# Four source slots, the output bias in the MLP half, turned blocks in runs of 1 KB, and two of four loads issued by GpSimd

## The diff under test

The source blocks rotate over four slots, and the load of block i + 2 waits for the residual sum of block i - 2. The residual sum adds the source itself; the output bias is added by GpSimd to x after it has come back from DRAM, in the MLP half. The two 128-column halves of a turned block are interleaved, so that each of the four loads moves runs of 1 KB and not 512 B; the transpose is done in two instructions for that. Of the four loads of the turned x2, GpSimd issues two, on a semaphore of its own. In the MLP step the addition of the second output tile is done ahead of the last low part of u. The loops of the attention half are written out. The diff, without declarations and the calls that only lose an argument:

```diff
@@ -28,6 +28,7 @@
 HD = D // HEADS
 HC = P // HD
 Q = 32
+RING = 4
 VW = P + 2
 KW = P + HC
 LN_EPS = 1e-5
@@ -126,8 +127,7 @@
-            src_sb = sb(ph, "src_sb", [P, 2, T, D])
-            srcb = sb(ph, "srcb", [P, 2, T, D])
+            src_sb = sb(ph, "src_sb", [P, RING, T, D])
@@ -244,20 +245,20 @@
         def blocks_of(source, result):
-            return nc.vector.transpose(result.rearrange("p (b t r) -> p t b r", b=D // Q, t=T),
-                                       source[:].rearrange("p t (b s) -> p t b s", s=Q))
+            for c in range(C):
+                last = nc.vector.transpose(result.rearrange("p (j c t r) -> p c t j r", c=C, t=T, r=Q)[:, c],
+                                           source[:, :, c * P:(c + 1) * P].rearrange("p t (j s) -> p t j s", s=Q))
+            return last
         def turned_quadrant(turned, dram, j):
-            return (turned[j * Q:(j + 1) * Q].rearrange("p a b -> p (a b)").rearrange("p (c q n) -> p c q n", c=C,
-                                                                                    q=P // Q),
-                    dram.rearrange("(q s) (c j n) -> j s c q n", s=Q, c=C, j=P // Q)[j])
+            return (turned[j * Q:(j + 1) * Q].rearrange("p a b -> p (a b)").rearrange("p (q n) -> p q n", q=P // Q),
+                    dram.rearrange("(q s) (j n) -> j s q n", s=Q, j=P // Q)[j])
         def by_token(turned, c):
-            return turned[:].rearrange("p a b -> p (a b)")[:, c * N:(c + 1) * N].rearrange(
-                "p (q t r) -> p t q r", t=T, r=Q)
+            return turned[:].rearrange("p a b -> p (a b)").rearrange("p (q c t r) -> p c t q r", c=C, t=T, r=Q)[:, c]
         def in_order(part):
@@ -290,12 +291,14 @@
                 dve.wait_ge(levels[n], 4 * j + 4)
                 nc.vector.tensor_scalar(veps[n][:], var[:], LN_EPS, None, ALU.add).then_inc(moments_done[n], 1)
-        def scale(pool, n, j):
+        def scale(pool, n, j, between=None):
             if exists(j, 1):
                 pool.wait_ge(norm_done[n], T * j)
             pool.wait_ge(moments_done[n], 2 * j + 2)
             nc.gpsimd.tensor_tensor(rstd[n][:], veps[n][:], half4[:], ALU.pow).then_inc(scale_done[n], 1)
+            if between:
+                between()
             pool.wait_ge(scale_done[n], 2 * j + 1)
             nc.gpsimd.tensor_tensor(nmr[n][:], nmean[n][:], rstd[n][:], ALU.mult).then_inc(scale_done[n], 1)
@@ -303,7 +306,7 @@
         def src_landed(engine, j, slot):
-            engine.wait_ge(s_src[slot], 16 * (j // 2 + 1) if isinstance(j, int) else j * 8 + (8 if slot else 16))
+            engine.wait_ge(s_src[slot], 16 * (j // RING + 1))
         @block.sync
         def _(sp):
@@ -317,12 +320,15 @@
             sp.dma_start(out_raw[:], out_w.rearrange("(c p) n -> p c n", p=P)).then_inc(s_wout, 16)
             sp.dma_start(w1_raw[:], w1.rearrange("(c p) n -> p c n", p=P)).then_inc(s_w1, 16)
-            def attention_step(i, slot, more):
-                turns = exists(i, DIRECT - 1) and (not isinstance(i, int) or i < S - 1)
-                if more:
-                    sp.wait_ge(srcb_done, i + 1)
-                    sp.wait_ge(xhat_done, T * i + T)
+            def attention_step(i):
+                turns = DIRECT - 1 <= i < S - 1
+                if i < S - 2:
+                    slot = (i + 2) % RING
+                    if i + 2 < RING:
+                        sp.wait_ge(xhat_done, T * i + T)
+                    else:
+                        sp.wait_ge(x_done, 2 * (i + 3 - RING))
                     sp.dma_start(src_sb[:, slot], rows_of(src_rows, i + 2)).then_inc(s_src[slot], 16)
                 if turns:
                     sp.wait_ge(blocks0_done, i + 2 - DIRECT)
@@ -335,26 +341,21 @@
                     sp.wait_ge(x_done, 2 * i)
                     sp.dma_start(rows_of(x_dram, i - 1), x_sb[:]).then_inc(s_stored, 16)
-            attention_step(0, 0, True)
+            attention_step(0)
             sp.dma_start(f1_raw[:], fw1.rearrange("(c p) n -> p c n", p=P)).then_inc(s_f1, 16)
             sp.dma_start(w2_raw[:], w2.rearrange("(m p) n -> p m n", p=P)).then_inc(s_w2, 16)
             sp.dma_start(f2_raw[:], fw2.rearrange("(m p) n -> p m n", p=P)).then_inc(s_f2, 16)
             sp.dma_start(row_b2[:], rows_in[:, ROW_B2:ROW_B2 + D].broadcast_to([P, D])).then_inc(s_rows, 16)
             sp.dma_start(row_fb2[:], rows_in[:, ROW_FB2:ROW_FB2 + D].broadcast_to([P, D])).then_inc(s_rows, 16)
-            for i in range(1, FIRST):
-                attention_step(i, i % 2, True)
-            with sp.Fori(FIRST, LAST, 2) as i:
-                attention_step(i, 1, True)
-                attention_step(i + 1, 0, True)
-            for i in range(LAST, S - 2):
-                attention_step(i, i % 2, True)
+            for i in range(1, S - 2):
+                attention_step(i)
             sp.wait_ge(s_stored, 16 * (S - 3))
             sp.wait_ge(w_lo, 2)
             sp.dma_start(x_in[:], rows_of(x_dram, 0)).then_inc(s_x, 16)
             sp.dma_start(r_sb[:], rows_of(src_rows, 0)).then_inc(s_res, 16)
-            attention_step(S - 2, 0, False)
-            attention_step(S - 1, 1, False)
+            attention_step(S - 2)
+            attention_step(S - 1)
             def load_x(j):
@@ -370,7 +371,7 @@
                 sp.wait_ge(blocks2_done, i)
                 sp.dma_start(x2_blocks, blocks[:]).then_inc(s_blocks2, 16)
                 sp.wait_ge(s_blocks2, 16 * i)
-                for j in range(P // Q):
+                for j in range(P // Q // 2):
                     sp.dma_start(*turned_quadrant(x2_turned, x2_blocks, j)).then_inc(s_turned2, 16)
             def mlp_step(i, ahead):
@@ -416,14 +417,13 @@
             pool.memset(eps4[:], LN_EPS).then_inc(setup_act, 1)
             pool.wait_ge(setup_act, 6)
-            def add_bias(j, slot):
-                if exists(j, 2):
-                    pool.wait_ge(x_done, 2 * j - 2)
-                src_landed(pool, j, slot)
-                for t in range(T):
-                    last = nc.gpsimd.tensor_tensor(srcb[:, slot, t], src_sb[:, slot, t], row_out[:], ALU.add)
-                last.then_inc(srcb_done, 1)
+            def add_bias(j):
+                pool.wait_ge(s_x, 16 * (j + 1))
+                nc.gpsimd.tensor_tensor(x_in[:], x_in[:],
+                                        row_out[:].rearrange("p (o d) -> p o d", o=1).broadcast_to([P, T, D]),
+                                        ALU.add).then_inc(xb_done, 1)
             def low_part(raw, parts, n):
@@ -447,36 +447,29 @@
                 pool.wait_ge(pool_levels, 4 * (j - 4) + 4)
                 nc.gpsimd.tensor_tensor(veps[LN_SRC][:], var[:], eps4[:], ALU.add).then_inc(moments_done[LN_SRC], 1)
-            def attention_step(i, slot):
-                if exists(i, DIRECT - 1):
+            def attention_step(i):
+                if i >= DIRECT - 1:
                     src_moments(i + 2)
                 scale(pool, LN_SRC, i + 2)
-                add_bias(i + 1, 1 - slot)
             scale(pool, LN_SRC, 0)
-            pool.wait_ge(s_rows_out, 16)
-            add_bias(0, 0)
             scale(pool, LN_SRC, 1)
-            for i in range(FIRST):
-                attention_step(i, i % 2)
+            for i in range(S - 2):
+                attention_step(i)
                 if i == 2:
                     low_part(w_scaled[:], [w[:].rearrange("p a b -> p (a b)") for w in w1s], 0)
                 if i == 3:
                     low_part(w2_raw[:], [w2_hl[:, :, 0:D], w2_hl[:, :, D:2 * D]], 1)
-            with pool.Fori(FIRST, LAST, 2) as i:
-                attention_step(i, 1)
-                attention_step(i + 1, 0)
-            for i in range(LAST, S - 2):
-                attention_step(i, i % 2)
+            pool.wait_ge(s_rows_out, 16)
+            add_bias(0)
             scale(pool, LN_X, 0)
-            add_bias(S - 1, 1)
             def mlp_step(i, back, front, ahead):
                 if front:
                     pool.wait_ge(s_res, 16 * (i + 2))
-                    pool.wait_ge(s_x, 16 * (i + 2))
+                    pool.wait_ge(xb_done, i + 2)
                     nc.gpsimd.tensor_tensor(r_sb[:], r_sb[:], x_in[:], ALU.add).then_inc(r_done, 1)
                     pool.wait_ge(r_done, 2 * (i + 1) + 1)
                     pool.wait_ge(x1_done, T * (i + 2))
@@ -484,10 +477,13 @@
                                             row_b2[:].rearrange("p (o d) -> p o d", o=1).broadcast_to([P, T, D]),
                                             ALU.add).then_inc(r_done, 1)
                 if exists(i, 1):
-                    scale(pool, LN_Z, i - 1)
+                    scale(pool, LN_Z, i - 1, lambda: pool.wait_ge(s_blocks2, 16 * i))
+                    for q in range(P // Q // 2, P // Q):
+                        pool.dma_start(*turned_quadrant(x2_turned, x2_blocks, q)).then_inc(s_turned2b, 16)
                 if back and front:
                     add_ffn_bias(i)
                 if ahead:
```

(89 more changed lines are left out.)

## The computation

```python
# x: [16, 512, 256]; 16 heads of 16; the feed-forward parts are 1024 wide
n = layer_norm(x, g1, be1)
q, k, v = split(n @ qkv_w + qkv_b)                 # per head
qf, kf = elu(q) + 1, elu(k) + 1
kv, z = einsum("bhnd,bhne->bhde", kf, v), kf.sum(tokens)
y = (qf @ kv) / max(qf . z, 1e-6)
a = x + (y @ out_w + out_b)                        # out_b is the output bias
h = gelu(layer_norm(a, g2, be2) @ w1 + b1)
x2 = layernorm(x + (a + h @ w2 + b2))
u = relu(x2 @ ternary(W1).T + fb1)
out = layernorm(x2 + (u @ ternary(W2).T + fb2))
```

## Where the time went without the edit

| | |
|---|---|
| time, median of 3 runs | 894.52 us (893.93 to 894.83) |
| the profiled execution: time, span | 894.93 us, 893.1 us |
| TensorE busy | 867.5 us (97%) |
| TensorE weight loads busy | 755.4 us (85%) |
| VectorE busy | 735.7 us (82%) |
| ScalarE busy | 526.2 us (59%) |
| GpSimd busy | 284.9 us (32%) |
| one GpSimd addition over 128x1024 | 2.42 us |
| one transpose of VectorE over 128x1024 | 1.24 us |
| one MLP step of the loop (585.60 to 622.70 us) | 37.10 us, TensorE busy 37.10 us |

### Its profile

One profiled execution on the slowest core, in us unless ns is written; L12 is line 12 of the kernel. 1 busy time (PEld: TensorE's weight loads), 2 busy tenths in 40 slices (PEclk: granted clock), 3 DMA queues, 4 the chain that ended last, 5 costly groups with the idle time before them and its releaser, 6 DMA issues.

```text
span 893.1 us, 15681 instructions
## 1 busy us (share of the span) xinstructions
PE 867.5 (97%) x5030; PEld 755.4 (85%) x5030; DVE 735.7 (82%) x1720; ACT 526.2 (59%) x933; POOL 284.9 (32%) x328
## 2 busy tenths in 40 slices
PE   6999999999998999999999999999999999999997
PEld 4888888988877888789898888888889888888896
DVE  7889988889998678878878788797887978879776
ACT  4665656666555483665746657466574665746634
POOL 3146332332331044142341424414234042340421
PEclk9999999999999999999999999999999999999999
DMA  8233334333341012232232322323223232232201
GB/s 286 80 119 141 119 117 142 117 131 140 106 142 48 25 48 106 92 110 94 70 134 81 114 94 70 132 82 114 94 70 134 83 111 94 70 137 84 85 24 48
DMA packets 66670, 91.38 MB, mean 102 GB/s; under 512 B 4944, under 2 KB 50384, under 8 KB 66640
## 3 DMA queue, kind: packets, MB, share of 16 engines
q1 hardware_dynamic: 66224, 90.20, 29.3%
q10 hardware_dynamic: 416, 0.80, 0.3%
HBM read 52.71 MB, written 38.27 MB: 102 GB/s over the span
## 4 chain that ended last, share of the span: by engine, by line
PE 69%; DVE 12%; DMA 10%; ACT 4%; issue 3%; SPq 2%; POOL 1%; DVEq 0%; ACTq 0%; POOLq 0%
PE pH L1230 22%; PE pO L1372 13%; PE pH L1391 12%; PE pO L1411 9%; PE pO L1377 6%; DMA xhat_blocks<-w_raw 3%; DMA w_raw<-xhat_blocks 2%; PE pO L1269 2%; DMA x_turned<-x_blocks 2%; PE pO L1230 2%; DMA x_blocks<-blocks 1%; SPq L332 1%; DVE w_raw L247 1%; PE pT L1294 1%; PE pT L1220 1%
## 5 line engine op out<-in xcount | busy, mean ns | idle before, releaser
L298 POOL TENSOR_TENSOR rstd<-veps,half 128x4 f32<-128x4 f32 x62 | 74.7, 1205 | 431.3 <-DVE veps L291 430.0
L1372 PE MATMUL pO<-w_hl,hT_h 128*128 128x512 f32 x512 | 133.1, 394 | 0.2 <-DVE r L1073 0.2
L1026 DVE TENSOR_TENSOR hT_l<-pH,hT_h 128x512 fp32r<-128x512 f32 x128 | 86.1, 689 | 48.2 <-ACT hT_h L666 47.9
L661 ACT ACTIVATE pH<-pH,b1c 128x512 f32<-128x512 f32 x128 | 84.7, 662 | 53.6 <-PE pH L1230 46.2
L1372 PEld LDWEIGHTS pO<-w_hl,hT_h 128*128 128x128 f32 x512 | 92.1, 189 | 19.7 <-DVE r L1073 3.6
L711 ACT ACTIVATE u_sb<-pH,cols 128x512 f32<-128x512 f32 x128 | 87.1, 689 | 27.2 <-PE pH L1391 27.1
L1145 DVE TENSOR_TENSOR uT_l<-u_sb,uT_h 128x512 fp32r<-128x512 f32 x128 | 88.6, 693 | 5.8 <-ACT uT_h L715 1.3
L678 ACT ACTIVATE x1T_h<-x 128x512 fp32r<-128x512 f32 x28 | 16.1, 624 | 117.7 <-DMA x<-x_blocks 117.7
L1391 PE MATMUL pH<-x2T_h,fq 128*128 128x512 f32 x256 | 79.3, 393 | 2.1 <-DVE hT_l L1026 2.0
L1230 PE MATMUL pH<-x1T_h,w_h 128*128 128x512 f32 x256 | 79.3, 391 | 0.0
L1230 PE MATMUL pH<-x1T_h,w_l 128*128 128x512 f32 x256 | 79.0, 390 | 0.0
(11 more groups left out here) (167 smaller groups left out, 1879.0 us busy)
## 6 DMA issues: line engine op xcount, KB each, us to landing
x_blocks<-blocks SPq DMA_DIRECT2D x28, 512.0 KB, 2.6
src_sb<-src_dram SPq DMA_DIRECT2D x16, 512.0 KB, 3.4
x_dram<-x_sb SPq DMA_DIRECT2D x16, 512.0 KB, 2.6
x_in<-x_dram SPq DMA_DIRECT2D x16, 512.0 KB, 3.8
r_sb<-src_dram SPq DMA_DIRECT2D x16, 512.0 KB, 3.3
out_dram<-o_sb SPq DMA_DIRECT2D x15, 512.0 KB, 3.3
x<-x_blocks SPq DMA_DIRECT2D x56, 128.0 KB, 2.9
x_turned<-x_blocks SPq DMA_DIRECT2D x56, 128.0 KB, 3.1
```

The lines of the kernel that those rows point to most:

```text
L298: nc.gpsimd.tensor_tensor(rstd[n][:], veps[n][:], half4[:], ALU.pow).then_inc(scale_done[n], 1)
L661: nc.scalar.activation(pH[:, m % 4], pH[:, m % 4], ACT.Gelu, bias=b1c[:, m:m + 1]).then_inc(g_done, 1)
L1026: nc.vector.tensor_tensor(hT[1][:, m], pH[:, m % 4], hT[0][:, m].bitcast(F32), ALU.subtract).then_inc(hl_done, 1)
L1372: return nc.tensor.matmul(pO[:, t % 2], hT[0][:, m, t * P:(t + 1) * P], w2_hl[:, m], start=m == 0, stop=m == M - 1)
```

## A guess before measuring

The prediction took TensorE as the bound, busy 867.5 of 893.1 us. From 894.5 us it took 3 (attention half) and 2.9 (MLP half), giving 888.6; it forecast 889.0 us, range 884 to 896.

## On the chip

Run time went up by 4.8%.

The changed kernel takes 937.25 us (median of 4 runs, 933.76 to 940.13) against 894.33 us before. The ratio is 1.0478, with a 95% interval of 1.0438 to 1.0518: slower by 4.8%, where 889.0 us was forecast. The profiled execution took 935.79 us, with a span of 934.0 us.

A forecast was written before the change was run, and what follows sets the result against it.

The forecast's parts named there:

- The attention half: In the attention half, earlier source loads recover most of VectorE's 6.7 us of waits, and 3 us of it on TensorE.
- The earlier addition of the second output tile: MLP steady step: adding the second tile earlier saves 0.22 us in each of some 13 steps, 2.9 us in all.
- GpSimd's issue of two loads of the turned x2: MLP half: halving SyncE's four issues saves about 1.2 us there, but GpSimd issues about 1 us late; counted 0.
- The added bias: On GpSimd: it costs 2.4 us there, but lies off the path, as GpSimd is busy 32% of the span.
- The transposes in two parts: On VectorE: they cost about 0.1 us each, mostly in its idle.
- The way to the other side: MLP half: GpSimd's slow issues land the turned x2 1 us later in 13 steps, about 901 us; slower 0.16.

## Review

### Why the prediction was wrong

It forecast a gain of 5 us, and the kernel lost 43 us. The main cause is a meeting of two parts of the change, neither of which was on the critical path by its own duration. GpSimd's two loads of the turned x2 land late, and VectorE's copies of it then fall into GpSimd's new addition of the output bias to x. In the step shown the two copies took 2.67 us and not 0.76, TensorE stood for 2.95 us, and its granted clock was 0.50 of full speed, the 1.2 GHz level, in the 2.7 us that followed. With both parts undone, all four loads issued by SyncE and the output bias left out, the kernel took 883.64 us (ratio 0.9894 to the kernel before). With only the bias added it took 896.26 us (1.0015), with only GpSimd's loads 899.36 us (1.0040), with both 937.25 us (1.0478).

The profile accounts for it. Between the kernel with both parts undone and the changed one the spans differ by 934.0 - 878.3 = 55.7 us. TensorE's wait ahead of the products with the turned x2 is 33.9 us in 13 places in the changed kernel and isn't listed in the other. The 13 blocks of products behind it take 117.3 us in all where 13 blocks at 7.46 us would take 97.0: 20.3 us more. The sum is 54.2 us. Where each part stood alone in the changed kernel, TensorE's waits were 12.2 and 10.8 us in all, at most 1.4 us each, the granted clock in the windows read stayed at 1.00, and a block took 7.46 to 7.72 us. So the waits together are 10.9 us longer than the two taken alone, and the slower blocks add 14.8 us more than they did there: a good half of what the meeting costs comes through the lower clock.

Point by point:

- The attention half was to give 3 us: right in sign, under-sized. The MLP half started 10.5 us earlier (287.38 to 276.85 us). The waits of VectorE for a source block fell from 6.7 to 3.2 us, and those of TensorE between 28 and 200 us, 4.7 us before, are gone. No run tells apart the four slots, the longer runs of the loads, the dropped copy with the bias and the written-out loops.
- The earlier addition of the second output tile was to give 0.22 us in each of 13 steps, 2.9 us: this step failed too, by less. The 0.22 us at the third tile did go; in the loop step read with both costly parts undone every such group takes 2.00 us. But the step still takes 37.08 us against 37.10, because the block of products with the turned x2 takes 7.46 us where it took 7.25 in most steps before, without a wait. The diff moves that tile in SBUF by changing the padding ahead of it; whether that is the reason wasn't tried.
- GpSimd's issue of two loads of the turned x2 was counted at 0: this step failed. Their issue on GpSimd takes 0.58 us each, and they land 4.6 us after it, against 2.7 us for SyncE's loads of the same 128 KB. The wait of VectorE for the turned x2 went from 7.7 to 22.5 us over the kernel. Put alone into the kernel before, in runs of 512 B, they made it 916.51 us against 895.18. In the changed kernel without the output bias they cost 15.7 us (899.36 against 883.64). No run tells apart GpSimd's later place, 1.0 us behind SyncE in the step shown, and its slower queue. There was nothing to gain from them either: with SyncE issuing all four in runs of 1 KB, VectorE didn't wait for the load at all.
- The added bias was to cost 2.4 us on GpSimd, off the path because GpSimd is busy 32% of the span: this step failed most. The addition was never waited for long, but while it runs, some of VectorE's instructions stand still. Even with the loads undone one low part took 2.90 us where it takes 0.69, and the kernel was 1.2% above the one without the addition. The trace of the kernel before had one such case, a low part of x1 that took 2.93 us, where the others take 0.69, beside an addition of GpSimd (from the chain; then from the timeline, whose row joins it with the one ahead of it):

```profile
346.36 2.93 DVE x1T_l L1051
```

```profile
345.75 3.54 DVE L1051 TENSOR_TENSOR x1T_l<-x,x1T_h 128x512 fp32r<-128x512 f32 x2 [1.32 <-ACT x1T_h L678]
346.34 2.40 POOL L480 TENSOR_TENSOR r_sb<-r_sb,x_in 128x1024 f32<-128x1024 f32 x1 [0.48 <-DMA r_sb<-src_dram]
```

- The transposes in two parts were counted at about 0.1 us each: right, the two halves took 1.3 us in the MLP step read with both costly parts undone, against 1.24.
- The way to the other side, 901 us, had the turned x2 landing 1 us later in 13 steps. That mechanism was there, and its 13 us were near the 15.7 us that the loads cost without the bias; that the time was then 899.36 us, close to 901, is in part luck, as the rest of the change had gained more than was forecast. What was missing is that the delay moves the copies into the addition, and that the longer idle is followed by a lower clock.

The rule by which VectorE stands still agrees with the Trainium skill, page "SBUF — State Buffer", section "SBUF: two separate sides": VectorE and GpSimd share a pair of SBUF ports, and of a GpSimd instruction and a VectorE operation in a fast two-port mode, or with two SBUF inputs against a GpSimd instruction that reads SBUF, the one that starts first has the pair for its whole length while the other stands still. By that rule the traces agree, though they don't show which mode a copy ran in: copies (up to 2.36 us for 0.42), a maximum of two SBUF operands (2.61 for 0.69) and low parts with two SBUF operands (2.90 for 0.69) were held; low parts that read PSUM kept to 0.69 us. Where the low part had started first, with the loads undone, GpSimd's addition took up to 2.94 us for 2.40.

The Trainium skill, page "DMA: Bandwidth & Descriptors", section "Issuing engine by pattern", calls loads from SyncE and ScalarE generally faster than those from GpSimd. The 2.7 against 4.6 us agree.

### What to carry to other kernels

That GpSimd is idle 68% of the time doesn't make work on it free: look at which VectorE instructions will run beside it, and where they read. Copies from SBUF to SBUF and instructions with two operands in SBUF, where they are near the critical path, need GpSimd quiet. Cutting the GpSimd work into pieces doesn't help when several such instructions queue up (935.74 us in four pieces, 937.25 in one). Look in the trace of before for single instances that take far longer than their kind: one of 2.93 us among others of 0.69 stood there. A load that decides when an engine starts was better issued by SyncE here (landed in 2.7 us against 4.6), and two small delays of one engine are to be priced together: their idle adds up, and a lower clock of TensorE can follow it.

### What the hardware showed that I had not expected

- In these traces a tensor-tensor instruction of VectorE over 128x512 is held or not by the place of its operands: 0.69 us with one in PSUM while GpSimd adds, up to 2.93 us with both in SBUF.
- Four GpSimd additions of 128x256 among four such VectorE instructions took 3.63 us, where one of 128x1024 took 2.39 us and four such pieces in the attention half of the kernel before about 2.8 us, and each VectorE instruction was some 0.52 us longer: the two engines take turns by instruction, and both slow down.
- After an idle of 2.95 us TensorE ran at a granted clock of 0.50 for the next 2.7 us, and at 0.97 on average over the 6.2 us behind. The idle times of the 13 steps lay between 1.7 and 3.2 us, and they did not all end alike: behind 2.86 us of idle a block took 7.71 us, behind 2.82 us it took 10.44.
